# Two attention layers and two expert layers: the causal mask moved from TensorE to GpSimd, with shorter setup, earlier statistics and routing among the expert tiles

## The diff under test

- The mask matmuls on the transposed scores are gone; GpSimd sets the masked probabilities to zero with an affine select, one a step, ahead of the product with the values. The mask matmuls on the first scores stay.
- Heads are loaded for two steps at a time, into a ring of six steps instead of four; two stores of the same part become one.
- The statistics of the first norm are taken one batch earlier; GpSimd's norm of a new batch moves from the last step of the group before to its first, and its norm of an old batch from the second to the third step of the group. In the causal layer the values' projection and the second transposes move one place later.
- Setup waits for five loads; the others and the clearing of the key ring go into the attention block.
- The routing of the second half runs among the first expert tiles instead of ahead of them; its counts come ahead of the fourth tile.

```diff
-RING = GROUPS
+RING = 3 * PAIR
...
-STORES = 16 * (PARTS - 1)
+FIRST, LAST = -GROUPS * (LEAD + 2), STEPS + GROUPS * LAG
+STORES = 16 * 2
...
             def _(sp):
...
-                load_x(0)
+                self.load_x(sp, 0)
                 sp.dma_start(self.ident, d["consts"][:, C_IDENT:C_IDENT + P]).then_inc(self.first_loaded, 16)
                 for n in ("a_q", "a_k", "a_v"):
                     sp.dma_start(self.w_att[n][:, :], d[f"w_{n}"]).then_inc(self.first_loaded, 16)
-                load_x(1)
-                edges(0)
...
-            @block.vector
-            def _(dve):
-                for i in range(RING):
-                    dve.memset(self.k_heads[i][:, :, :].bitcast(F32), 0.0)
...
+    def early(self, sp):
+
+        d = self.dram
+        self.load_x(sp, 1)
+        sp.dma_start(self.rows["a_o"][:, :], self.every_row("rows_a_o", D)).then_inc(self.row_loaded, 16)
+        self.store_edges(sp, 0)
+        self.load_x(sp, 2)
+        sp.dma_start(self.staged_masks, d["masks"]).then_inc(self.masks_loaded, 16)
...
+    def load_heads(self, sp, m, loaded):
+
+        b, g = divmod(m * PAIR, GROUPS)
+        rows = slice(g * P, (g + PAIR) * P)
+        slots = slice(m * PAIR % RING, m * PAIR % RING + PAIR)
+        q = self.q_rows[b % SLOTS][rows, :].rearrange("(g p) n -> p g n", p=P)
+        sp.dma_start(self.q_heads[:, slots, :].bitcast(F32), q).then_inc(loaded, 16)
+        k = self.k_rows[b % SLOTS][rows, :].rearrange("(g p) n -> p g n", p=P)
         for j in range(QUAD):
             r = slice(ROW * j, ROW * j + ROW)
-            sp.dma_start(self.k_heads[t % RING][r, j, :].bitcast(F32), k[r, :]).then_inc(loaded, 16)
+            sp.dma_start(self.k_heads[r, slots, j, :].bitcast(F32), k[r, :, :]).then_inc(loaded, 16)
...
+        def later_batch(t):
+
+            return new_batch(t + 2 * GROUPS)
...
-                        if causal:
-
-                            mm = pe.matmul(out[:, P:3 * P], self.ident_b[:, :], self.key_mask[:, :],
-                                           start=False, stop=True, skip_group_check=True)
...
+                    aux_third(g, old)
...
                     if exists(t, 3):
-                        pe.wait_ge(probs_ready, 2 * (t - 2))
+                        if causal:
+                            pe.wait_ge(masked, t - 2)
+                        else:
+                            pe.wait_ge(probs_ready, 2 * (t - 2))
...
-                    if not rotary and u == 2 and next_batch(t) is not None:
-                        new_stats(next_batch(t))
+                    if not rotary and u == 2 and later_batch(t) is not None:
+                        new_stats(later_batch(t))
...
+                    if t == FIRST + GROUPS and L == "a":
+                        for i in range(RING):
+                            dve.memset(self.k_heads[:, i, :, :].bitcast(F32), 0.0).then_inc(heads_zeroed, 1)
...
+                def mask(s, g):
+
+                    pool.wait_ge(probs_ready, 2 * (s + 1))
+                    diagonal = probs[g % 2][:, :, P:3 * P].rearrange("p j (k q) -> p j k q", k=2)
+                    pool.affine_select(diagonal, diagonal, [[0, QUAD], [0, 2], [1, P]], ALU.is_ge, 0.0,
+                                       base=0, channel_multiplier=-1).then_inc(masked, 1)
...
+                    if causal and exists(t, 3):
+                        mask(t - 3, (g - 3) % GROUPS)
                     if 0 <= t < STEPS:
                         values(t, g)
...
-                    if g == 3 and nxt is not None:
+                    if g == 0 and nxt is not None:
 
                         at_least(pool, xaT_done, nxt)
                         self.norm_rows(pool, "p", nxt, norm, self.xn)
+                    if g == 2 and old is not None:
+                        self.norm_rows(pool, "f", old, norm2, self.work[:, row_tiles(old), :])
+                    if g == 3 and nxt is not None:
...
-        BEFORE = 4
+        COUNT, TURNS = 3, (0, 1, 1, 2, 3, 4, 5, 5, 6, 7)
...
-                if routing is not None:
-
-                    routing.count(pe)
-                    pe.wait_ge(routing.done, 13)
-                    pe.wait_ge(routing.copied, 1)
...
+                        if routing is not None and isinstance(t, int) and t == COUNT:
+
+                            routing.count(pe)
+                            pe.wait_ge(routing.done, 13)
+                            pe.wait_ge(routing.copied, 1)
                         pe.transpose(PS[:, XT_BANK, 0:P], xs[v], self.ident).then_inc(xT_done, 1)
...
-                if routing is not None:
-                    for stage in routing.stages[:BEFORE]:
-                        stage(dve)
...
+                        for n, turn in enumerate(TURNS):
+                            if t == turn:
+                                routing.stages[n](dve)
```

More of the change, by code:

```diff
@@ L271, in __init__ @@
                                   for part in ("hi", "lo"))
-        self.q_heads = [sb(f"q_heads{i}", [P, S], F32R) for i in range(RING)]
-        self.k_heads = [sb(f"k_heads{i}", [P, QUAD, S], F32R) for i in range(RING)]
+        self.q_heads = sb("q_heads", [P, RING, S], F32R)
+        self.k_heads = sb("k_heads", [P, RING, QUAD, S], F32R)
         self.w_gate = [sb(f"w_gate_{n}", [P, EXPERTS * HIDDEN], F32R) for n in ("hi", "lo")]
@@ L341, in setup @@
         nc, d = self.nc, self.dram
-        self.first_loaded, self.x1_loaded, self.masks_loaded, self.table_loaded, self.edges_stored = (
-            self.sem(n) for n in ("first_loaded", "x1_loaded", "masks_loaded", "table_loaded", "edges_stored"))
+        self.first_loaded, self.x1_loaded, self.masks_loaded, self.table_loaded, self.edges_stored, self.row_loaded = (
+            self.sem(n) for n in ("first_loaded", "x1_loaded", "masks_loaded", "table_loaded", "edges_stored",
+                                  "row_loaded"))
         constant_set = self.sem("constant_set")
@@ L389, in _, with load_x, store_edges @@
                     pool.memset(self.v_ones[g][:, :, :, DH:DH + 1], 1.0)
+    def load_x(self, sp, b):
+        tiles = slice(PAIR * b, PAIR * (b + 1))
+        sp.dma_start(self.X[:, tiles, :], self.x_tiles(0)[:, tiles, :]).then_inc(self.x_loaded[b], 16)
+    def store_edges(self, sp, i):
+        for rows in (self.q_rows[i], self.k_rows[i]):
+            sp.dma_start(self.part_rows(rows, PARTS - 1), self.dram["shift_rows"]).then_inc(self.edges_stored, 16)
+    def early(self, sp):
[5 more added lines that the diff above has]
+        sp.dma_start(self.staged_masks, d["masks"]).then_inc(self.masks_loaded, 16)
+        self.store_edges(sp, 1)
+        self.load_x(sp, 3)
+        self.store_edges(sp, 2)
+        self.load_x(sp, 4)
     def part_rows(self, rows, part):
@@ L395, in store_parts @@
     def store_parts(self, sp, b, n, stored):
-        rows = (self.q_rows, self.k_rows)[n][b % SLOTS]
+        rows = (self.q_rows, self.k_rows)[n][b % SLOTS].rearrange("(p r) n -> p r n", r=PARTS)
         hi, lo = (part[b % 2][:, n, :].bitcast(F32) for part in (self.qk_hi, self.qk_lo))
[L399 to L406, removed]
+        hi_at, lo_at = ((slice(0, 2), 2), (slice(0, 3, 2), 1))[n]
+        sp.dma_start(rows[:, hi_at, :], hi.unsqueeze(1).to_broadcast((P, 2, S))).then_inc(stored, 16)
+        sp.dma_start(rows[:, lo_at, :], lo).then_inc(stored, 16)
+    def load_heads(self, sp, m, loaded):
[5 more added lines that the diff above has]
+        k = self.k_rows[b % SLOTS][rows, :].rearrange("(g p) n -> p g n", p=P)
         for j in range(QUAD):
             r = slice(ROW * j, ROW * j + ROW)
-            sp.dma_start(self.k_heads[t % RING][r, j, :].bitcast(F32), k[r, :]).then_inc(loaded, 16)
+            sp.dma_start(self.k_heads[r, slots, j, :].bitcast(F32), k[r, :, :]).then_inc(loaded, 16)
     def every_row(self, name, n):
@@ L423, in tables @@
             pool.tensor_copy(to[:, :], self.staged_masks[:, at:at + n]).then_inc(masks_done, 1)
-        pool.wait_ge(self.first_loaded, 16 * 5)
+        pool.wait_ge(self.first_loaded, 16 * 4)
         pool.tensor_copy(self.ident_b[:, :], self.ident).then_inc(masks_done, 1)
@@ L452, in load @@
         def load(sp, t):
+            if t == FIRST:
+                self.early(sp)
+            if t == -GROUPS:
+                self.store_edges(sp, 3)
+            if -GROUPS <= t < -1:
+                self.load_x(sp, t + GROUPS + 5)
             if t == 0:
@@ L503, in norm_stats @@
         mean_var = self.mean_var[w][b % 2]
+        at_least(dve, s["var_done"], PAIR * b)
         for j in range(PAIR):
@@ L571, in attention @@
         (xaT_done, xaT_ready, proj_done, hi_ready, rot_done, turned_ready, qk_used, v_done, v_used,
-         o_done, x_ready, x2T_done, x2T_ready, lg_done, lg_used, biased, w_scaled) = (
+         o_done, x_ready, x2T_done, x2T_ready, lg_done, lg_used, biased, w_scaled, heads_zeroed, masked) = (
             self.sem(f"{tag}_{n}") for n in
```

(119 more changed lines are left out.)

2 lines of the change are left out of this document (removed).

## The program it belongs to

```python
x = x + attn_a(layernorm(x), ...)      # 16 heads of 8, no mask, x is 16 x 256 x 128 float32
x = x + ffn(layernorm(x), ...)         # 8 experts, top 2, hidden 512
x = x + attn_b(layernorm(x), ...)      # 16 heads of 8, rotary q and k, causal
x = x + ffn(layernorm(x), ...)

# in attn_b
dots = jnp.einsum('bnih,bnjh->bnij', q, k)
mask = i[:, None] < i[None, :]
dots = jnp.where(mask, jnp.float32(-100000.0), dots)
attn = jax.nn.softmax(dots, axis=-1)
o = jnp.einsum('bnij,bnjh->bnih', attn, v)

# in ffn
vals, idx = jax.lax.top_k(xf @ wg.T + bg, 2)
weights = softmax of vals at idx, zero elsewhere
for e in range(8):
    g, u = xf @ Wgate[e].T, xf @ Wup[e].T
    out = out + (g * sigmoid(g) * u) @ Wdown[e].T * weights[:, e:e+1]
```

## Baseline

| | |
|---|---|
| time, median of 3 runs | 1357.41 us (1357.15 to 1358.95) |
| the profiled execution | 1357.4 us, span 1355.6 us |
| TensorE busy (matmul) | 1137.5 us, 84% |
| VectorE busy | 795.9 us, 59% |
| GpSimd busy | 636.2 us, 47% |
| ScalarE busy | 563.0 us, 42% |
| mask matmuls on the transposed scores (line 697) | 256, 72.7 us, 284 ns each |
| granted TensorE clock, mean | 0.936 |

### Profiler output for the unedited kernel

One profiled execution on the slowest core, in us unless ns is written; L12 is line 12 of the kernel. 1 busy time (PEld: TensorE's weight loads), 2 busy tenths in 40 slices (PEclk: granted clock), 3 DMA queues, 4 the chain that ended last, 5 costly groups with the idle time before them and its releaser, 6 DMA issues. The chain is left out here.

```text
span 1355.6 us, 28026 instructions
## 1 busy us (share of the span) xinstructions
PE 1137.5 (84%) x8357; PEld 887.9 (66%) x8396; DVE 795.9 (59%) x2140; ACT 563.0 (42%) x993; POOL 636.2 (47%) x1174
## 2 busy tenths in 40 slices
PE   2779899889779997999389999988994999899950
PEld 1557666667558886888256776766773788688840
DVE  2558778888664543544247777778673655345532
ACT  1336666566523342334124455544452333333320
POOL 3335544257407106840377786343762360188026
PEclk9989999999969997999589999999997899999985
DMA  4773433233103112211223332322330121122122
GB/s 127 258 227 107 136 115 109 80 112 117 39 26 95 52 39 62 70 51 37 70 82 94 103 108 85 91 80 88 104 97 16 51 87 43 45 71 68 43 68 77
DMA packets 142431, 116.20 MB, mean 86 GB/s; under 512 B 24704, under 2 KB 136064, under 8 KB 142208
## 3 DMA queue, kind: packets, MB, share of 16 engines
q1 hardware_dynamic: 134144, 98.22, 24.3%
q0 software_dynamic: 8192, 16.79, 4.1%
HBM read 63.54 MB, written 52.43 MB: 86 GB/s over the span
## 5 line engine op out<-in xcount | busy, mean ns | idle before, releaser
L931 DVE TENSOR_REDUCE row_max<-PS 128x2 f32<-128x512 f32 (+1 forms) x448 | 294.8, 686 | 45.1 <-PE PS L665 34.7
L916 ACT ACTIVATE scratch<-PS 128x1024 f32<-128x1024 f32 (+1 forms) x256 | 233.8, 915 | 85.8 <-PE PS L697 62.5
L1288 DVE TENSOR_TENSOR scratch<-PS,scratch 128x512 f32<-128x512 f32 x160 | 110.7, 692 | 194.8 <-PE PS L1236 194.8
L692 PE MATMUL PS<-q_shifted,k_heads 128*128 128x256 f32 x1024 | 206.4, 319 | 18.9 <-DVE q_shifted L1003 18.8
L1261 ACT ACTIVATE scratch<-PS 128x512 f32<-128x512 f32 x160 | 95.8, 599 | 281.7 <-PE PS L1225 281.7
L665 PE MATMUL PS<-k_heads,q_heads 128*128 128x512 f32 x448 | 197.1, 476 | 2.1 <-DMA k_heads<-k_rows 2.1
L1244 PEld LDWEIGHTS PS<-w_down,scratch 128*128 128x128 f32 x1280 | 169.0, 193 | 17.7 <-issue 3.9
L692 PEld LDWEIGHTS PS<-q_shifted,k_heads 128*128 128x128 f32 x1024 | 157.4, 195 | 30.3 <-DVE q_shifted L1003 25.0
L1244 PE MATMUL PS<-w_down,scratch 128*128 x1280 | 170.2, 276 | 3.0 <-ACT scratch L1261 3.0
L1122 POOL DMA_INDIRECT y_rows<-y_slots,slot x96 | 94.2, 981 | 166.3 <-POOLq L1176 140.4
L1103 POOL DMA_INDIRECT x_slots<-work,slot x128 | 125.1, 978 | 98.7 <-DVE gate L258 64.2
(11 more groups left out here) (154 smaller groups left out, 1891.2 us busy)
## 6 DMA issues: line engine op xcount, KB each, us to landing
q_heads<-q_rows SPq DMA_DIRECT2D x128, 128.0 KB, 2.0
k_heads<-k_rows SPq DMA_DIRECT2D x512, 32.0 KB, 1.9
scratch<-x_slots SPq DMA_DIRECT2D x160, 64.0 KB, 1.8
y_slots<-scratch SPq DMA_DIRECT2D x160, 64.0 KB, 1.6
q_rows<-qk_hi SPq DMA_DIRECT2D x64, 128.0 KB, 1.9
k_rows<-qk_hi SPq DMA_DIRECT2D x64, 128.0 KB, 2.0
x_slots<-y_rows SPq DMA_DIRECT2D x2, 2560.0 KB, 12.6
q_rows<-qk_lo SPq DMA_DIRECT2D x32, 128.0 KB, 1.9
```

Of the source, the lines that this page charges most:

```text
L692: mm = pe.matmul(out[:, at:at + S], self.k_heads[g][:, j, k * P:(k + 1) * P], self.q_shifted[g % 2][:, :], start=(k == 0), stop=(k == 1 an ...
L916: act.activation(probs[g % 2][:, 2 * part:2 * part + 2, left:2 * S], PS[:, KEYS_BANK + 2 * part:KEYS_BANK + 2 * part + 2, left:2 * S], ACT ...
L931: dve.tensor_reduce(self.row_max[g % 2][:, q, heads[0]:heads[-1] + 1, SHIFT_ROW:SHIFT_ROW + 1], out, AX.X, ALU.max).then_inc(max_ready, 1)
L1288: dve.tensor_tensor(hid[1 - u], PS[:, UP_BANK + 1 - u, :], sg[1 - u], ALU.mult)\
```

## Forecast, written ahead of the run

TensorE was taken as nearly always at work in the second attention, with GpSimd's 166 us filling the gather stretch. 14 + 8 + 6 + 8 - 8 = 28 us off 1357.4 gave about 1329 us, range 1295 to 1370.

## On the chip

The edit saved 1.8% of the run time.

The changed kernel takes 1333.78 us (median of 4, 1332.24 to 1334.91) where the kernel before took 1357.28 us beside it: a ratio of 0.9824, 95% interval 0.9807 to 0.9841, 23.5 us less. The profiled execution took 1332.83 us. One of the four executions of a later run, the one with the mask back in matmuls, took 1894.26 us at a mean granted clock of 0.558, where the other three took 1311.5 to 1313.5 us at 0.94; its ratio goes by those three, its median by all four.

A forecast was written before the change was run, and what follows sets the result against it.

The forecast's parts named there:

- Setup: Start of the kernel: with five loads ahead of them, the first statistics start about 8 us earlier than 13.43 us.
- the filling of the pipelines: Start of each attention: statistics a batch ahead take a few us from each filling, say 6 us together.
- the mask's move: Second layer's attention: 30 steps win about 0.48 us each, 14 us; in the 34 gather steps 8 us may be lost.
- The price of the select: GpSimd, second attention: one affine select a step of 1,024 elements a partition, estimated at 1.3 us.
- the forecast's other side: Second attention: select at the scalar multiply's rate, over 3 us a step, GpSimd paces all, about 1395 us; slower 0.19.
- The matmuls taken away: TensorE, second attention: four mask matmuls a step, about 0.12 us each, 0.48 us a step, 31 us over 64 steps.
- Routing: Expert tiles: the first transpose, started ahead of the count, comes about 4 us earlier in each layer, 8 us together.
- The paired loads: Head loads for two steps at a time: claimed to shorten no wait that the author sees.

## Afterwards

### Why the prediction was right in the sum, and wrong on the norm and the mask

**What made the kernel faster.** The main cause is the first layer norm of a new batch, computed earlier: statistics a batch ahead, and GpSimd's rows in the first step of the group before instead of the last. With that part alone put back the kernel took 1361.8 us, 28 us more than the changed kernel's 1333.8, and lost the whole gain. The prediction named only the filling of the pipelines and gave it 6 us. The step that failed was to look for the norm only there. In the kernel before it was also late in the first half of the first attention, where TensorE stood for it five times, 0.9 to 2.1 us each. One of these, from the timeline before:

```profile
181.03 0.40 POOL L490 CAST w_up_hi<-work 128x256 fp32r<-128x256 f32 x1 [3.34 <-DMA work<-in_w_up]
...
184.02 1.58 POOL L538 TENSOR_SCALAR xn<-X,mean_var_p,rstd_p 128x128 f32<-128x128 f32 x2
...
185.75 0.41 PE L730 MATMUL PS<-consts,xn 128*128 128x128 f32 x2 [2.09 <-POOL xn L538]
```

GpSimd stood 3.34 us for a piece of the expert weights, did the norm only after that, and TensorE stood 2.09 us for the norm. In the changed kernel the wait for the piece is still there, and costs nothing, since the rows are ready long before:

```profile
139.69 0.40 POOL L501 CAST w_up_hi<-work 128x256 fp32r<-128x256 f32 x1 [2.71 <-DMA work<-in_w_up]
...
142.78 0.38 PE L744 MATMUL PS<-consts,xn 128*128 128x128 f32 x2
```

TensorE stood idle before these transposes for 53.5 us in the kernel before, 16.6 us in the changed kernel (the start of either attention block) and 65.1 us with the norm put back. In the rest of the first attention the old order costs almost nothing: steps 32 to 35 take 17.36 us in either kernel. Of the 28 us some 5.6 us are an effect of that experiment, which put the clearing of the key ring ahead of the first statistics (first transposes at 14.36 instead of 8.73 us), so the norm is worth about 22 us here: about 10.7 us in filling the two pipelines (where 6 were forecast), 8.4 in the first 32 steps, and about 4 net in the causal attention, where GpSimd also has the selects and TensorE, with the norm late, waited 6.9 us for it between steps 24 and 60. The kernel before, without selects, shows no wait for the norm in these steps, so that part belongs to the two changes together.

**What made it slower.** The prediction gave the mask's move 14 us won in free steps and 8 us lost in the steps that share GpSimd with the gather, a net 6 us won. It costs 21 us: with the mask back in matmuls, and all else changed, the kernel took 1312.8 us. The price of the select was near (1.10 us; 1.3 us estimated). The step that failed was to add busy times, 121.9 + 34 x 1.3 = 166 us, to lay them beside the 168 us of the stretch, and to conclude that it stays as long but for 8 us. The count of steps was off too: the stretch holds 31 steps (124 mask matmuls), and the last gather transfer starts at 812.24 us, in step 22, so 24 steps carry the gather and 40 do not. But the sum fails by its own terms: busy time leaves out the gaps of GpSimd. In 16 gather steps of the changed kernel it was busy for 83 of 96.1 us and waited 3.1 us for other engines; the rest are gaps between its own instructions. And the stretch to compare with was not the old one: with the mask in matmuls and the other parts of the change, the same 16 steps took 80.1 us, with TensorE at work for 79.75 of them. There GpSimd had 66.98 us of work and 10.2 us of such gaps; 16 selects of 1.10 us more make about 95 us (an estimate), near the 96.1 measured. In these steps TensorE stood 14.9 us for the select.

My later theory, that the select came late because gather and norms shared the even steps, fell as well: with the gather on the odd steps the kernel took 1333.8 us, and GpSimd worked without waiting for anyone while TensorE stood 2.5 us for it. The total of GpSimd's work and gaps sets the pace; this other order of the gather changed nothing.

The Trainium skill (GPSIMD Engine Reference, section 4.1, Engine selection) calls elementwise operations with one input on GpSimd roughly line-rate. The select's 1.10 us beside the memset's 0.95 us for the same 1,024 elements fits that; the multiply by a column of scalars, 0.617 us for only 128 elements, does not. So the forecast's other side, a select at that multiply's rate and 1395 us, did not come: at that row's rate 1,024 elements would take 4.9 us.

**The matmuls taken away** were sized at 0.12 us each from their distance in the timeline. In eight steps with GpSimd free the two forms took 39.40 and 37.04 us: 0.07 us won for each of 32 matmuls. TensorE's busy time fell by more, from 39.40 to 35.99 us, 0.11 us each, so the size was near; but without them TensorE no longer sets the pace alone and stood idle for 1.05 us. Their listed 0.28 us is far off, as the prediction said.

**Setup** was forecast at 8 us and measured 6.5 (1341.3 against 1334.8 us): near, within the spread of its executions (1335.4 to 1343.9 us). **Routing** among the tiles was forecast at 8 us and measured 4.9 (1339.7 against 1334.8 us): the first layer's first tile comes 4.7 us sooner, but the stages that run among the tiles hold up the next ones, and by tile 12 the lead is 1.6 us; in the second layer 3.0 of 4.6 us are left there.

**The sum.** 28 us were forecast and 23.5 measured, largely because two errors, of 16 and 27 us, were of opposite sign: that the sum came so near is luck. The four parts, each put back alone, give 22 + 6.5 + 4.9 - 21 = 12 us; the rest of about 11 us is not isolated. It holds the moved values' projection, the paired loads, the later second norm, and what the parts do to each other. The traces point to the projection: before, TensorE waited 13.8 us in the causal attention for the rotated keys ahead of it, 4.4 of them in the 16 gather steps; with the projection moved and the mask in matmuls these steps show no such wait and are 4.1 us shorter (84.20 to 80.10 us). It was not put back alone, so this is not shown. The paired loads show nothing in the stretch where both kernels take 17.36 us. In the last three steps of the causal attention the changed kernel loses 3.2 us, and none with the mask in matmuls (49.8 us ahead of the kernel before at step 60 and at step 63). Among the first 12 expert tiles behind them it loses 4.9 us, and 1.2 with the routing ahead of the tiles.

### What to carry to other kernels

Before work is moved to an engine with idle time, look at the stretch where that engine is busiest, count its gaps as well as its instructions, and compare with the pace that the bottleneck could have there, not with the pace that it has. Where an engine does one instruction after another, as GpSimd did here, an operand may be late because of a wait for something unrelated ahead of it: the norm moved ahead of such waits was the largest gain, about 22 us. Put each part of a mixed change back alone: here one part cost nearly as much as the whole change gained.

### What the hardware showed that I had not expected

In the gather stretch the granted clock of TensorE was 0.91 in the mean, where it was 1.00 before the change and 1.00 with the mask in matmuls; so for a part of the time the lower level, 1.2 of 2.4 GHz, was granted. What went before was standing still. Two groups of 16 products with the values in the changed kernel, one after a wait for the select and one a step later without a wait:

```profile
719.46 1.51 PE L721 MATMUL PS<-scratch,v_ones 128*32 128x256 f32 x16 [3.41 <-POOL scratch L1105]
...
725.14 0.86 PE L721 MATMUL PS<-scratch,v_ones 128*32 128x256 f32 x16
```

The granted clock was 0.50 during the first and 1.00 during the second. A late select thus costs TensorE its wait and something more: in the 16 gather steps TensorE was busy for 79.82 us, as long as with the mask in matmuls (79.75 us), although 64 matmuls were gone.
